# Quantisation steps in pairs, earlier loads of X, and split float32r scores for five batches of a cross-attention and FFN kernel

### What is the reference?

```python
def xattn(Q, K, V):                       # Q = layernorm(x), K = V = ctx
    s = einsum('bdn,bdm->bnm', Q, K) / sqrt(128)
    return einsum('bvn,bnm->bvm', V, sigmoid(s))

def ternary_quant(w, g=64):
    w = w.astype(bfloat16)
    scale = clip(mean(abs(w in groups of 64)), 1e-8, None)
    q = clip(round(w / scale), -1, 1)
    return w + (q * scale - w)            # in bf16

x = x + xattn(layernorm(x), ctx, ctx)
gate, up = split(layernorm(x) @ ternary_quant(w_gate_up).T)
h = silu(gate) * up
x = x + rms_norm(h) @ ternary_quant(w_proj).T
```

### What was edited?

Quantisation passes take two steps at once (2048 columns); the magnitudes, the group sums and their way out of PSUM stay one step at a time, now at other slots. Six steps instead of four are left for the first FFN block. X has four semaphores and is loaded two slots further ahead, and ctx is issued ahead of the slot's weight transposes. For batches 2 to 6, ScalarE casts Q and K to float32r, VectorE subtracts to get the remainders, and the scores are hi x hi + hi x lo + lo x hi. The buffer `x2_parts` now lies in half of `w_diff`, and the w_proj steps are taken in another order. Cut to its core:

```diff
-    STEPS_OF_SLOT = {2: (0,), 3: (1, 2), 4: (3,), 5: (4, 5), 6: (6,), 7: (7,), 8: (8, 9), 9: (10,), 10: (11,),
-                     11: (12, 13), 12: (14,), 13: (15,), 14: (16,), 15: (17, 18), 16: (19,)}
-    STEP_OF_CHUNK = {1: 20, 4: 21, 6: 22, 9: 23}
-    MAGNITUDES_AT = {2: 21, 5: 22, 7: 23}
-    CASTS_AT = {0: 0, 1: 1, 3: 2, 6: 3, 8: 4, 11: 5, 12: 6, 14: 7}
-    PASSES_OF_SLOT = (0, 0, 0, 6, 14, 23, 31, 40, 48, 57, 65, 72, 79, 86, 94, 102, 107)
-    PASSES_OF_CHUNK = (109, 112, 114, 117, 119, 122, 125, 128, 130, 133, 136, 138, 141, 144)
+    SPLIT = (2, 3, 4, 5, 6)
+    STEPS_OF_SLOT = {1: (0,), 2: (1,), 3: (2,), 4: (3,), 5: (4,), 6: (5,), 7: (6, 7), 9: (8, 9), 10: (10, 11),
+                     12: (12, 13), 14: (14, 15), 15: (16, 17)}
+    TURNS_AT = {3: (2, 3), 5: (4, 5), 6: (6,), 7: (7, 8), 8: (9,), 9: (10, 11), 10: (12,), 11: (13, 14), 12: (15,),
+                13: (16, 17), 14: (18,), 15: (19,), 16: (20,), 17: (21,)}
+    STEP_OF_CHUNK = {0: 18, 1: 19, 4: 20, 5: 21, 8: 22, 9: 23}
+    MAGNITUDES_AT = {2: 20, 3: 21, 6: 22, 7: 23}
+    CASTS_AT = {3: 0, 4: 1, 8: 2, 9: 3, 11: 4, 12: 5, 14: 6, 15: 7}
+    PASSES_OF_SLOT = (0, 0, 0, 3, 5, 8, 11, 16, 20, 24, 28, 31, 34, 37, 41, 47, 49)
+    PASSES_OF_CHUNK = (51, 52, 54, 55, 57, 59, 60, 62, 64, 65, 67, 69, 70, 72)
...
-        x2_parts = sb("x2_parts", [P, 2, D], F16)
         w_in = [sb(f"w_in{i}", [P, W_COLS], BF16) for i in range(2)]
-        w_abs = [sb(f"w_abs{i}", [P, W_COLS], BF16) for i in range(2)]
-        w_scale = [sb(f"w_scale{i}", [P, W_COLS], BF16) for i in range(2)]
-        w_diff = sb("w_diff", [P, W_COLS], BF16)
+        w_abs = [sb("w_abs0", [P, 2, W_COLS], BF16)]
+        w_scale = [sb("w_scale0", [P, 2, W_COLS], BF16)]
+        w_diff = sb("w_diff", [P, 2, W_COLS], BF16)
...
-            sb("beside_h_lo", [P, 8, TOK], F32, phase1)
-            wp_early = [sb(f"wp_early{i}", [P, W_COLS], BF16, phase1) for i in range(4)]
-            w_abs += [sb(f"w_abs{i}", [P, W_COLS], BF16, phase1) for i in (2, 3)]
-            w_scale += [sb(f"w_scale{i}", [P, W_COLS], BF16, phase1) for i in (2, 3)]
+            q_hi, q_lo, k_hi, k_lo = ([sb(f"{name}{i}", [P, D], F32R, phase1) for i in range(2)]
+                                      for name in ("q_hi", "q_lo", "k_hi", "k_lo"))
+            wp_early = sb("wp_early", [P, 4, W_COLS], BF16, phase1)
+            w_abs.append(sb("w_abs1", [P, 2, W_COLS], BF16, phase1))
+            w_scale.append(sb("w_scale1", [P, 2, W_COLS], BF16, phase1))
...
+        x_in = [sem(f"x_in{i}") for i in range(4)]
+        high_ready, low_ready = sem("high_ready"), sem("low_ready")
...
+        ATTENTION_STEPS = 18
...
+        def turned_pair(m):
+
+            return turned(2 * m, 2)
+
+        def pair_buffer(m):
+
+            return (m + 1) % 2
...
-            def load_x(b, p):
-                wait(sp, var_ready, b - 1)
-                sp.dma_start(row(X1, b), batch(x, b)).then_inc(x_in[p], 16)
+            def load_x(b):
+                wait(sp, var_ready, b - 3)
+                sp.dma_start(row(X1, b), batch(x, b)).then_inc(x_in[b % 4], 16)
...
-            load_x(0, 0)
+            load_x(0)
             load_ctx(0, 0)
-            load_x(1, 1)
+            load_x(1)
             load_ctx(1, 1)
+            load_x(2)
+            load_x(3)
+            turn(0)
+            turn(1)
...
-                load_x(b, b % 2)
-                for n in STEPS_OF_SLOT[b]:
+                if b + 2 <= LAST:
+                    load_x(b + 2)
+                load_ctx(b, b % 2)
+                for n in TURNS_AT.get(b, ()):
                     turn(n)
-                load_ctx(b, b % 2)
...
-                for n in STEPS_OF_SLOT.get(b + 3, ()):
-                    if n >= 2:
-                        load_w(n)
-                if b >= LAST - 1:
-                    load_w(ATTENTION_STEPS + b - (LAST - 1))
+                for n in TURNS_AT.get(b + 3, ()):
+                    load_w(n)
...
+            def high_parts(b):
+
+                act.wait_ge(ctx_in[b % 2], 16 * (b // 2 + 1))
+                act.wait_ge(qk_done, b * 2 - 2)
+                nc.scalar.activation(k_hi[b % 2][:, :], C[b % 2][:, :], ACT.Copy).then_inc(high_ready, 1)
+                act.wait_ge(q_ready, b + 1)
+                nc.scalar.activation(q_hi[b % 2][:, :], normed[b % 2][:, :], ACT.Copy).then_inc(high_ready, 1)
...
+                if b + 1 in SPLIT:
+                    high_parts(b + 1)
...
+            def low_parts(b):
+                made = SPLIT.index(b) * 2
+                dve.wait_ge(high_ready, made + 1)
+                nc.vector.tensor_tensor(k_lo[b % 2][:, :], C[b % 2][:, :], k_hi[b % 2][:, :].bitcast(F32),
+                                        ALU.subtract).then_inc(low_ready, 1)
+                dve.wait_ge(high_ready, made + 2)
+                nc.vector.tensor_tensor(q_lo[b % 2][:, :], normed[b % 2][:, :], q_hi[b % 2][:, :].bitcast(F32),
+                                        ALU.subtract).then_inc(low_ready, 1)
...
-            def q_minus(n):
-                wait(dve, w_quant, n)
-                dve.wait_ge(w_step, passed(n, 1))
-                nc.vector.tensor_tensor(w_diff[:, :], w_scale[buffer_of(n)][:, :], w_abs[buffer_of(n)][:, :],
-                                        ALU.subtract).then_inc(w_step, 1)
...
+            def q_floor(m):
+                dve.wait_ge(wscale_ready, 2 * m + 2)
+                nc.vector.tensor_scalar(flat(w_scale, m), flat(w_scale, m), BF16_1E8, None, ALU.max).then_inc(w_step, 1)
+
+            def q_minus(m):
+                wait(dve, w_quant, m)
+                dve.wait_ge(w_step, passed(m, 1))
+                nc.vector.tensor_tensor(diff, flat(w_scale, m), flat(w_abs, m), ALU.subtract).then_inc(w_step, 1)
+
...
+            def q_sign(m):
+                dve.wait_ge(w_step, passed(m, 5))
+                nc.vector.scalar_tensor_tensor(turned_pair(m).bitcast(U32), turned_pair(m).bitcast(U32), 0x80008000,
+                                               diff.bitcast(U32), ALU.bitwise_and,
                                                ALU.bitwise_or).then_inc(w_quant, 1)
...
-                    ln1_stats(b + 2, p, 16 * (b // 2 + 2))
-                quantise(min(at + 1, end), min(at + 2, end))
+                    ln1_stats(b + 2)
+                if b + 1 in SPLIT:
+                    low_parts(b + 1)
                 if ln2_slot(b):
                     ln2_stats(b - LN2_AT)
                 if ahead:
                     ln1_stats_made(b + 2)
-                quantise(min(at + 2, end), min(at + 3, end))
-                if ahead:
                     ln1_aggregate(b + 2, p)
+                quantise(min(at + 1, end), min(at + 2, end))
                 if ln2_slot(b):
                     ln2_stats_made(b - LN2_AT)
-                quantise(min(at + 3, end), min(at + 4, end))
-                if ln2_slot(b):
                     ln2_aggregate(b - LN2_AT)
                 if ahead:
                     ln1_variance(b + 2, p)
                 if b == LAST:
                     residual(b - 1)
-                quantise(min(at + 4, end), min(at + 5, end))
                 if ln2_slot(b):
                     ln2_variance(b - LN2_AT)
-                quantise(min(at + 5, end), min(at + 6, end))
+                quantise(min(at + 2, end), min(at + 3, end))
                 if LN2_AT <= b < LAST:
                     residual(b - 1)
                 if ln2_slot(b):
                     ln2_apply(b - LN2_AT, x2_early[(b - LN2_AT) % 2], buffers=2)
-                quantise(min(at + 6, end), end)
+                quantise(min(at + 3, end), end)
...
+                if i == 0 and b in SPLIT:
+                    pe.wait_ge(low_ready, SPLIT.index(b) * 2 + 2)
                 wait(pe, sig_ready, b * 2 + i - 1)
                 for r in range(2):
                     n = slice((2 * i + r) * P, (2 * i + r + 1) * P)
-                    last = nc.tensor.matmul(pair[i][:, r, :], normed[p][:, n], C[p][:, :], start=True, stop=True)
+                    if b in SPLIT:
+                        nc.tensor.matmul(pair[i][:, r, :], q_hi[p][:, n], k_hi[p][:, :], start=True, stop=False)
+                        nc.tensor.matmul(pair[i][:, r, :], q_hi[p][:, n], k_lo[p][:, :], start=False, stop=False)
+                        last = nc.tensor.matmul(pair[i][:, r, :], q_lo[p][:, n], k_hi[p][:, :], start=False, stop=True)
+                    else:
+                        last = nc.tensor.matmul(pair[i][:, r, :], normed[p][:, n], C[p][:, :], start=True, stop=True)
...
-                            pe.wait_ge(w_quant, j * PER_J + cc + 1)
+                            pe.wait_ge(w_quant, (j * PER_J + cc) // 2 + 1)
```

More of the change, by code:

```diff
@@ L132, in xattn_ffn @@
         ss_bank = w_bank[:, 0, 0:TPB]
-        wp_turned = [t[:, :] for t in wp_early] + [x2T[:, TPB + i, :].bitcast(BF16) for i in range(4)]
+        x2_parts = w_diff[:, 1, :].bitcast(F16).rearrange("p (a n) -> p a n", a=2)
         sq_sums = [sq_acc, normed[1]]
```

(99 more changed lines are left out.)

### What does the profiler show before the change?

How to read it: one execution, slowest core, us unless ns; L and a number is a source line. 1 busy time by engine, 2 the same in 40 slices (tenths; PEclk the granted TensorE clock), 3 DMA queues, 4 the chain that set the end, 5 groups by cost and what they waited for, 6 DMA issues and landing times.

```text
span 479.5 us, 6355 instructions
## 1 busy us (share of the span) xinstructions
PE 472.9 (99%) x1938; PEld 260.3 (54%) x1946; DVE 271.6 (57%) x490; ACT 191.4 (40%) x268; POOL 163.2 (34%) x150
## 2 busy tenths in 40 slices
PE   8999999999999999999999999999999999999997
PEld 3444444444444445885444488644448864444785
DVE  4266999799977876333767621267672015555211
ACT  3666575757577866111434400134340003343100
POOL 2231313154312222432565720066663005454300
PEclk9999999999999999999999999999999999999999
DMA  7887869669883434232111000111101110000011
GB/s 173 166 170 149 170 148 184 127 141 163 133 145 81 73 68 83 49 87 67 22 22 22 19 24 24 44 23 22 22 0 22 44 44 2 0 0 0 0 45 44
DMA packets 56850, 33.79 MB, mean 70 GB/s; under 512 B 43648, under 2 KB 47744, under 8 KB 56832
## 3 DMA queue, kind: packets, MB, share of 16 engines
q1 hardware_dynamic: 49152, 23.08, 20.6%
q0 software_dynamic: 7680, 10.49, 14.1%
HBM read 20.97 MB, written 4.19 MB: 52 GB/s over the span
## 4 chain that ended last, share of the span: by engine, by line
PE 89%; DMA 6%; DVE 2%; SPq 1%; issue 1%; POOL 0%; DVEq 0%
PE pair L797 46%; PE acc L819 24%; PE acc L740 9%; PE pair L723 7%; DMA X<-x 4%; DMA w_in<-w_gate_up 2%; PE w_bank L731 2%; PE acc L714 1%; PE w_bank L831 1%; SPq L213 1%; DVE stats L484 0%; DVE X L505 0%; SPq L209 0%; POOL rstd L272 0%; DVE X L697 0%
## 5 line engine op out<-in xcount | busy, mean ns | idle before, releaser
L797 PE MATMUL pair<-x2T,WT 128*128 128x512 f16 (+1 forms) x1024 | 222.3, 379 | 0.1
L797 PEld LDWEIGHTS pair<-x2T,WT 128*128 (+1 forms) x1024 | 99.9, 98 | 121.2 <-issue 1.3
L329 POOL TENSOR_TENSOR sq_acc<-sq_acc,silu 128x512 f32<-128x512 f32 x48 | 79.5, 1657 | 124.4 <-ACT silu L454 124.4
L819 PE MATMUL acc<-WpT,h_hi 128*128 128x512 f32 x256 | 100.8, 394 | 0.0
L819 PE MATMUL acc<-WpT,h_lo 128*128 128x512 f32 x256 | 99.7, 390 | 0.0
L667 DVE TENSOR_TENSOR h<-silu,pair 128x512 f32<-128x512 f32 x64 | 44.0, 688 | 64.2 <-PE pair L797 53.8
L454 ACT ACTIVATE silu<-h 128x512 f32<-128x512 f32 x64 | 40.2, 628 | 82.1 <-DVE h L667 82.1
L446 ACT ACTIVATE silu<-pair 128x512 f32<-128x512 f32 x64 | 37.9, 592 | 85.1 <-PE pair L797 84.3
L740 PE MATMUL acc<-scores,VT 128*128 128x512 f32 x128 | 57.7, 593 | 1.0 <-DVE X L505 1.0
L723 PE MATMUL pair<-C,normed 128*128 128x512 f32 x128 | 57.8, 594 | 0.3 <-DVE normed L500 0.2
L679 DVE TENSOR_TENSOR h_lo<-h,h_hi 128x512 f32 (+1 forms) x64 | 52.7, 824 | 6.3 <-ACT h_hi L453 1.4
(11 more groups left out here) (61 smaller groups left out, 315.8 us busy)
## 6 DMA issues: line engine op xcount, KB each, us to landing
X<-x SPq DMA_DIRECT2D x16, 256.0 KB, 3.3
C<-ctx SPq DMA_DIRECT2D x16, 256.0 KB, 3.2
w_in<-w_gate_up POOLq DMA_DIRECT2D x16, 256.0 KB, 5.0
out<-X SPq DMA_DIRECT2D x16, 256.0 KB, 2.0
w_in<-w_proj POOLq DMA_DIRECT2D x8, 256.0 KB, 5.5
sq_acc<-silu POOLq DMA_DIRECT2D x8, 256.0 KB, 3.3
normed<-silu POOLq DMA_DIRECT2D x8, 256.0 KB, 3.3
WT<-w_in SPq DMA_TRANSPOSE x16, 3.2
```

Source lines behind the costliest of these rows:

```text
L329: nc.gpsimd.tensor_tensor(sq_acc[:, :], sq_acc[:, :], silu[cc % 2][:, :], ALU.add).then_inc(acc_ready, 1)
L797: last = nc.tensor.matmul(pair[p][:, side, :], w[:, k * P:(k + 1) * P], rows, start=(k == 0 and part == 0), stop=(k == KD - 1 and part == 1))
L819: last = nc.tensor.matmul(acc[u % 2][:, :], rows[:, c, u * P:(u + 1) * P], WpT[:, c, :], start=(c == 0 and part == 0), stop=(c == HC - 1 a ...
```

### What were the times without the change?

| | before |
|---|---|
| median of 3 runs | 481.65 us (480.63 to 481.81) |
| the profiled execution's own time | 481.36 us |
| its span in the profile | 479.5 us |
| TensorE matmuls busy | 472.9 us (99%) |
| VectorE busy | 271.6 us (57%) |
| ScalarE busy | 191.4 us (40%) |
| GpSimd busy | 163.2 us (34%) |
| chain of waits, share of PE | 89% |
| granted TensorE clock | 1.0 |

### What did the forecast say?

TensorE was taken to bound the attention stage (busy 86.66 us of 87.30 us from 46.0 us on). Sum: 481.65 - 3.5 (split scores) - 0.3 (residual wait) + 0.5 (given back) = 478.3 us, range 476.8 to 480.6.

### What happened to the run time?

New time over old: 1.0078, so slower.

The changed kernel took 485.57 us (median of 22 runs, 481.21 to 490.22) against 480.65 us (median of 22 runs) for the kernel before: ratio 1.0078, 95% interval 1.0059 to 1.0096. It is slower; 478.3 us was forecast. The ratio is taken over the fast runs alone, without the five slowest of the 22 (488.70 to 490.22 us), and is smaller than the quotient of the two medians. The profiled execution took 487.83 us with a span of 486.0 us.

What follows compares the result with a forecast made beforehand.

Steps and rivals of the forecast that it cites:

- the price of a split batch: Attention scores, batches 2 to 6: three float32r passes take 2.74 us instead of 3.44, saving 0.70 us each, 3.5 in five.
- the wait of 0.56 us for a late residual: Attention stage: TensorE's 0.6 us wait for a residual VectorE made late may go, since X lands earlier; 0.3 us counted.
- VectorE keeps pace with passes of double width: Attention stage: double-width pass about 1.25 us instead of 1.48; despite 6.9 us of subtractions, VectorE stays under the 7.1 us slot.
- some 0.5 us given back: Attention stage: longer chain ctx, cast, subtraction, scores, with coarser passes in front of residuals, costs some 0.5 us.
- the way to the other side: ScalarE awaiting next ctx before present sigmoids delays TensorE about a microsecond in five slots; wider passes delay residuals: 483 us; slower 0.07.
- what acts on phase 1 was taken to end with phase 1: Whole kernel: what comes off TensorE in batches 2 to 6 comes off the end, if its feeding engines keep pace; 3.5 us.

### Why was the prediction wrong?

The main cause of 485.57 us in place of 478.3 us: the change created three waits of TensorE that the sum did not hold (2.1 us ahead of the scores of batch 2, 2.1 us ahead of two group sums and 1.75 us ahead of the sum of squares, in its profiled execution), in a kernel where TensorE had lost under 3 us to waits in all. Each was taken away in turn: with the ctx of batch 2 loaded ahead of a weight transpose the kernel went from 1.0078 to 1.0028 of the time before, with two group sums moved one chunk on as well to 0.9975 (0.9942 to 1.0007), and with TensorE's code also shifted by 21 instructions (seven matmuls of the start cut into four pieces each) to 0.9929 (0.9901 to 0.9956), 477.85 us. That is near the 478.3 us forecast (0.9930 of the time before): the gain is real, and the schedule around it spent more than all of it. That the two agree so closely is partly luck: counted from the scores of batch 1, the attention stage with ctx ahead gained 4.3 us where 3.3 us were forecast, and a later start and small waits took about 1 us of it back in the profile of the kernel with all three edits.

- *Right: the price of a split batch.* Forecast 2.74 us instead of 3.44 us, 3.5 us in five batches. Measured: 12 matmuls at 0.23 us, and 7.07 us instead of 7.74 us for a slot with a split batch; phase 1 became 3.7 us shorter (without the two moved sums) once ctx came in time. That holds the wait of 0.56 us for a late residual, which went away altogether (0.3 us was counted).
- *Right: VectorE keeps pace with passes of double width.* 1217 ns for 2048 columns against 742 ns for 1024, and its busy time in the attention stage fell from 80.1 of 87.3 us to 67.4 of 85.2 us, in part because some passes moved to the first FFN block. The Trainium skill, VectorE: DVE Perf Modes, in the section on the TRN2 errata, says that an instruction on SBUF pays a fixed cost that one large tile pays only once; the trace agrees, two narrow passes being 0.27 us dearer than one wide.
- *Wrong: the term "some 0.5 us given back".* It covered the longer chain from ctx to scores. In the profiled execution that chain alone cost 2.1 us at batch 2: ctx was issued at 13.89 us, behind two transposes, and landed 4.9 us later; ScalarE, in order, casts it ahead of the sigmoids of batch 1 and so held them back. With ctx issued 3.25 us earlier both waits were gone. The prediction had named this very wait as the way to the other side, but as a microsecond in each of five batches; it came in one, at the start. Later loads of ctx also stand behind the transposes of the slot before, but came in time.
- *Wrong: what acts on phase 1 was taken to end with phase 1.* The schedule leaves six quantisation steps instead of four for the first FFN block and puts their group sums behind consecutive chunks (a chunk is one step of gate and up). The prediction counted nothing for it. One PSUM bank then has to be emptied within one chunk (3.45 us) by a ScalarE that is a microsecond late, because it has a cast or a magnitude to do in between: 2.1 us of waits. With two of the sums one chunk later gate and up fell from 60.20 to 57.78 us, against 56.79 us before.
- *Not seen at all: the change's own instructions.* With twenty more matmuls in phase 1, a 16 KB packet of instructions was loaded while the last of the DMAs that add up squares ran. That DMA landed after 5.3 instead of 3.3 us, and TensorE waited 1.75 us for the sum. In the profiled execution the clock then fell to half from 202 to 208 us: some 14 matmuls at 0.43 us instead of 0.23 us, 2.8 us more. Without the split, with everything else as changed, that wait isn't there (projection 30.23 us) and the kernel took 483.89 us, so that the split, as it was placed, earned nothing that can be told. With the split kept and TensorE's program 21 instructions longer at its start, the packet came ahead of that DMA, which landed after 3.3 us, and the kernel, with the other two waits already taken away, went from 480.18 to 477.85 us.

What stays open: that it is TensorE's instructions which that packet carries is inferred from its shift with TensorE's program, as no row names its owner; how a packet that takes about 0.9 us itself (5.9% of sixteen engines' time in one microsecond, an estimate) makes a DMA land 2 us later; why the clock fell behind some of these waits and not behind others; and a rest of 0.45 us in gate and up of the changed kernel (3.41 - 0.86 - 2.1), of which 0.3 us went with the waits.

### What carries over to other kernels?

Where one engine is busy 99% of the span, a faster operation is worth its price only if every later meeting point still has its slack: go through the order lists behind the change, stage by stage, and ask of each shared buffer how long its reader has to empty it. Two steps through one PSUM bank behind consecutive pieces of work leave the reader one piece's time, less whatever stands ahead of it in its queue. When a stage loses time that nothing in it explains, cut the two traces at the same instructions and compare stage by stage; here it took one table to see that the loss lay behind the changed code.

### What did the runs show of the hardware?

A packet of instructions (16 KB: the page counts 10 such packets with 0.16 MB) came in the same stretch as the last DMA that adds up squares in five profiled executions, and that DMA landed after 4.8 to 5.4 us in four of them and after 3.9 us in the fifth; in the three where the packet came before or after, it landed after 3.3 us. Shifting TensorE's program by 21 instructions moved one kernel from the first group to the second. The Trainium skill, Runtime: NRT & Kernel Launch, section on instruction fetch mechanics, says that a sequencer fetches its code in blocks of 16 KiB through a DMA queue of its own and that the cost is mostly hidden. The size agrees with these packets; the cost wasn't hidden in the five executions, where TensorE waited 0.5 to 1.9 us for the sum that this DMA feeds.

After a wait of 1.75 us, with eight matmuls of one column behind it, TensorE's granted clock fell from 1.00 to 0.50 (2.4 to 1.2 GHz) for 6 us in the changed kernel's profile: there the clock cost 2.8 us, more than the idling. A wait of this size does not always do that. With ctx of batch 2 loaded earlier, a wait of 1.89 us at the same place left the clock at 1.00. With only ScalarE's work in the first FFN block reordered, it was the other way round within one execution: the 1.53 us at batch 2 were followed by some 3 us at 0.50 (matmuls 0.43 us apart instead of 0.23 us), and 1.74 us ahead of the sum of squares by 1.00. The first of these two waits:

```profile
20.95 0.77 PE L769 MATMUL pair<-k_hi,q_hi 128*128 128x512 f32 x1 [1.53 <-ACT scores L457]
...
21.94 0.63 PE L771 MATMUL pair<-k_hi,q_lo 128*128 128x512 f32 x1
```
